# A graph network kernel: when the second table is read back, and in what order the last chunks of the second and third pass are worked

**Profiler page.** How to read it: one execution, slowest core, us unless ns; L and a number is a source line. 1 busy time by engine, 2 the same in 40 slices (tenths; PEclk the granted TensorE clock), 3 DMA queues, 4 the chain that set the end, 5 groups by cost and what they waited for, 6 DMA issues and landing times.

```text
span 1184.1 us, 17881 instructions
## 1 busy us (share of the span) xinstructions
PE 978.1 (83%) x5722; PEld 725.5 (61%) x5722; DVE 625.9 (53%) x2401; ACT 291.8 (25%) x700; POOL 812.4 (69%) x858
## 2 busy tenths in 40 slices
PE   0578989899994698999999987698888689978766
PEld 0246767677772476777777765476566467756454
DVE  7686758676732233343334355967366656433331
ACT  4220131313111122223334363011311311212212
POOL 3777777777663777776667662777777777777770
PEclk9989989999997799999999999899999889999868
DMA  8536363633334335547363333433333553333431
GB/s 276 163 109 223 109 229 107 227 113 111 103 116 157 105 116 168 178 119 237 104 221 115 112 116 126 149 105 110 112 107 113 170 158 114 112 116 105 123 115 32
DMA packets 74362, 162.86 MB, mean 138 GB/s; under 512 B 15831, under 2 KB 44566, under 8 KB 73751
## 3 DMA queue, kind: packets, MB, share of 16 engines
q0 software_dynamic: 40320, 110.15, 31.4%
q1 hardware_dynamic: 33943, 51.49, 12.7%
HBM read 135.67 MB, written 25.91 MB: 136 GB/s over the span
## 4 chain that ended last, share of the span: by engine, by line
PE 70%; DVE 13%; issue 9%; ACT 5%; DVEq 2%; DMA 1%; SPq 0%; ACTq 0%
PE dense_ps L1552 25%; PE build_ps L1523 10%; PE quad_ps L1325 8%; PE window_ps L1339 7%; DVE sel L784 4%; DVE part L938 3%; PE ps_a L1369 2%; PE ps_a L1354 2%; PE ps_c L1392 2%; PE ps_b L1417 2%; PE ps_c L1403 2%; ACT rel_t L1151 2%; PE ps_a L1417 2%; PE ps_a L1403 2%; PE ps_c L1417 2%
## 5 line engine op out<-in xcount | busy, mean ns | idle before, releaser
L583 POOL DMA_INDIRECT rows<-table_messages,msg_idx x336 | 322.4, 960 | 128.3 <-issue 101.4
L1552 PE MATMUL dense_ps<-part,hid 128*128 128x256 f32 x1400 | 340.7, 389 | 8.0 <-DVE acc L956 4.3
L583 POOL DMA_INDIRECT rows<-table_mid,src_idx x252 | 238.3, 946 | 114.4 <-issue 70.6
L583 POOL DMA_INDIRECT rows<-table_hidden,src_idx x252 | 242.3, 962 | 94.8 <-issue 87.2
L1552 PEld LDWEIGHTS dense_ps<-part,hid 128*128 128x128 f32 x1400 | 268.2, 195 | 62.4 <-issue 22.1
L805 DVE TENSOR_TENSOR acc<-window_ps,acc 128x128 f32 x210 | 60.1, 286 | 343.4 <-PE window_ps L1339 343.4
L1086 ACT ACTIVATE spread_rows<-quad_ps 128x256 f32<-128x256 f32 x210 | 80.1, 382 | 588.8 <-PE quad_ps L1325 573.0
L1325 PE MATMUL quad_ps<-rows,sel 128*32 128x256 f32 x1680 | 142.5, 412 | 96.4 <-issue 72.2
L1523 PE MATMUL build_ps<-keyed,lo_hot 128*128 128x300 f32 x504 | 180.2, 459 | 19.4 <-DVE part L938 15.6
L938 DVE TENSOR_TENSOR part<-build_ps,part 128x300 f32 x252 | 116.9, 464 | 138.4 <-PE build_ps L1523 130.9
L1339 PEld LDWEIGHTS window_ps<-spread,spread_rows 128*128 128x128 f32 x840 | 131.8, 201 | 37.8 <-ACT spread_rows L1086 19.8
(11 more groups left out here) (190 smaller groups left out, 844.5 us busy)
## 6 DMA issues: line engine op xcount, KB each, us to landing
kept_parts<-part SPq DMA_DIRECT2D x3, 3200.0 KB, 11.8
part<-kept_parts SPq DMA_DIRECT2D x15, 640.0 KB, 6.6
hid<-table_messages SPq DMA_DIRECT2D x2, 3072.0 KB
table_messages<-out_rows SPq DMA_DIRECT2D x23, 256.0 KB
rows<-table_messages,msg_idx POOLq DMA_INDIRECT x336
rows<-table_hidden,src_idx POOLq DMA_INDIRECT x252
rows<-table_mid,src_idx POOLq DMA_INDIRECT x252
nodes<-x SPq DMA_DIRECT2D x5, 640.0 KB, 7.2
```

Of the source, the lines that this page charges most:

```text
L583: pool.indirect_dma_start(rows[:, slot, s, :], None, table[p][:, :], bass.IndirectOffsetOnAxis(ap=index, axis=0))\
L1552: last = nc.tensor.matmul(dense_ps[:, k * WINDOW:(k + 1) * WINDOW], hid[:, c, k * P:(k + 1) * P], parts[own.place][:, c, :], start=(c == 0 ...
```

**Old kernel.**

- median of 3 runs: 1189.46 us
- the profiled execution, its own time: 1185.95 us
- its span: 1184.1 us
- mean granted clock of TensorE: 0.946
- TensorE busy with matmuls: 978.1 us (83%)
- GpSimd busy: 812.4 us (69%)
- VectorE busy: 625.9 us (53%)
- ScalarE busy: 291.8 us (25%)
- chain that ended last: PE 70%, DVE 13%, issue 9%, ACT 5%

**Task.**

```python
h = relu(layernorm(x))
h = segment_sum((h @ W1)[src] * weight, dst)        # pass 0
x = x + segment_sum((h @ W2)[src] * weight, dst)    # pass 1
h = relu(layernorm(x))
msg[e] = edge_nn(h[src[e]], W_rel[type[e]])         # two layers with relu
agg = segment_sum(msg, dst)                         # pass 2
i, f, g, o = split(agg @ W_ih.T + b_ih + b_hh)
hn = sigmoid(o) * tanh(sigmoid(i) * tanh(g))
out = x + mlp(hn)                                   # 256 -> 128 -> 128 -> 256
```

**Change tried.**

1. `load_mid` waits, besides what it waited for, until the five late stores of the second table have landed.
2. End of pass 1: TensorE works the product of chunk 15 (`apply`) ahead of the first relation layer of chunk 14; the other steps of the two chunks are put in another order on TensorE and ScalarE.
3. End of pass 2: the layers after the gates of the last pair (20, 21) go chunk by chunk, with chunk 20 in `quad_ps` and chunk 21 in `window_ps`, each with its own semaphore count and its own store; two of the last pair's gate products come ahead of the first layer of the pair 18, 19; the result of chunk 24 is written to `dense_ps`, so that the gate products of the pair 18, 19 need not wait until it is read.

```diff
@@ -352,6 +352,19 @@
 
             return 1 if n == PAIRS - 1 else 0
 
+        def parts_of(n, c):
+
+            if last_pair(n):
+                return [((quad_ps, window_ps)[i], i * P, rows_of(x)) for i, x in enumerate(pair_of(c))]
+            return [(ps_a[0], 0, width(c))]
+
+        def alone(c):
+
+            return c == CHUNKS - 1
+
+        def third_bank(n, c, i):
+            return dense_ps if alone(c) else (ps_b, ps_c)[i][last_pair(n)]
+
         def pair_of(c):
             return (c,) if c == CHUNKS - 1 else (c, c + 1)
 
@@ -444,6 +457,7 @@
                 for v in range(REL):
                     sp.wait_ge(mid_stored[v], 16 * (LATE // REL))
                 sp.wait_ge(group_applied, FIRST_SECOND)
+                sp.wait_ge(late_stored, 16 * (CHUNKS - LATE))
                 for a, b in LATE_PARTS:
                     sp.dma_start(hid[:, a:b, :], table[1][a * P:b * P, :].rearrange("(c p) f -> p c f", p=P))\
                         .then_inc(mid_loaded, 16)
@@ -475,7 +489,12 @@
             def store_result(n, c):
                 sp.wait_ge(y_ready, n + 1)
                 v = last_pair(n)
-                if len(pair_of(c)) == 2:
+                if v == 1:
+                    for i, x in enumerate(pair_of(c)):
+                        sp.wait_ge(y_ready, n + 1 + i)
+                        sp.dma_start(out[x * P:x * P + rows_of(x), :], out_rows[v][0:rows_of(x), i, :])\
+                            .then_inc(y_stored, 16)
+                elif len(pair_of(c)) == 2:
                     sp.dma_start(out[c * P:(c + 2) * P, :].rearrange("(r p) f -> p r f", p=P), out_rows[v][:, :, :])\
                         .then_inc(y_stored, 16)
                 else:
@@ -510,6 +529,7 @@
                     if n == 4:
                         load_messages(1)
                     store_result(n, c)
+                sp.wait_ge(y_stored, 16 * (PAIRS + 1))
             with sp.Else():
                 sp.wait_ge(edges_in, 48)
                 sp.wait_ge(msg_ready, 1)
@@ -527,7 +547,7 @@
                     if p == 2:
                         for n in range(PAIRS):
                             store_result(n, 2 * n)
-            sp.wait_ge(y_stored, 16 * PAIRS)
+                sp.wait_ge(y_stored, 16 * PAIRS)
 
         @block.gpsimd
         def _(pool):
@@ -850,22 +870,25 @@
                     .then_inc(cell_ready, 1)
 
             def lstm_out(n, c):
-                v, m = last_pair(n), width(c)
+                v = last_pair(n)
                 dve.wait_ge(cell_tanh_ready, n + 1)
                 dve.wait_ge(out_gate_ready, n + 1)
-                nc.vector.tensor_tensor(gate_o[v][:, :, 0:m], gate_o[v][:, :, 0:m], gate_g[v][:, :, 0:m], ALU.mult)\
-                    .then_inc(lstm_ready, 1)
+                for ps, a, m in parts_of(n, c):
+                    nc.vector.tensor_tensor(gate_o[v][:, :, a:a + m], gate_o[v][:, :, a:a + m],
+                                            gate_g[v][:, :, a:a + m], ALU.mult).then_inc(lstm_ready, 1)
 
             def result(n, c):
                 v = last_pair(n)
-                dve.wait_ge(mlp3_done, n + 1)
                 dve.wait_ge(nodes_ready, n + 1)
                 if v == 0 and n > 0:
                     dve.wait_ge(y_stored, n * 16)
                 for i, x in enumerate(pair_of(c)):
+                    dve.wait_ge(mlp3_done, n + 1 + i if v == 1 else n + 1)
                     last = nc.vector.tensor_tensor(out_rows[v][0:rows_of(x), i, :],
-                                                   (ps_b, ps_c)[i][v][0:rows_of(x), 0:D],
+                                                   third_bank(n, c, i)[0:rows_of(x), 0:D],
                                                    chunk_nodes(x)[0:rows_of(x), :], ALU.add)
+                    if v == 1 and i + 1 < len(pair_of(c)):
+                        last.then_inc(y_ready, 1)
                 last.then_inc(y_ready, 1)
 
             def chunk_before(p, q):
@@ -903,8 +926,8 @@
                     c, d = ORDER[2][a], ORDER[2][b]
                     lstm_out(a, c)
                     output_bias(b, d)
+                    cell_state(b, d)
                     result(a, c)
-                    cell_state(b, d)
                     lstm_out(b, d)
                     result(b, d)
 
@@ -1142,9 +1165,10 @@
                 nc.scalar.activation(hidden_t[v][:, :, 0:m], pair(ps_b[v])[:, :, 0:m], ACT.Copy)\
                     .then_inc(turned_copied, 1)
 
-            def rel_first(n, c):
+            def rel_first(n, c, relations=range(REL)):
                 v, m = lane(n), rows_of(c)
-                for r, ps in enumerate((ps_c[v], ps_b[v])):
+                for r in relations:
+                    ps = (ps_c[v], ps_b[v])[r]
                     act.wait_ge(rel1_done, REL * n + (r + 1))
                     for k in range(K):
                         q = r * K + k
@@ -1185,18 +1209,19 @@
                 nc.scalar.activation(gate_g[v][:, :, 0:m], gate_i[v][:, :, 0:m], ACT.Tanh).then_inc(cell_tanh_ready, 1)
 
             def mlp_first(n, c):
-                v, m = last_pair(n), width(c)
-                act.wait_ge(mlp1_done, n + 1)
-                nc.scalar.activation(mlp1_t[v][:, 0:m], ps_a[v][:, 0:m], ACT.Relu, bias=b1[:, 0:1])\
-                    .then_inc(mlp1_ready, 1)
+                for i, (ps, a, m) in enumerate(parts_of(n, c)):
+                    act.wait_ge(mlp1_done, n + 1 + i)
+                    nc.scalar.activation(mlp1_t[last_pair(n)][:, a:a + m], ps[:, 0:m], ACT.Relu, bias=b1[:, 0:1])\
+                        .then_inc(mlp1_ready, 1)
 
             def mlp_second(n, c):
-                v, m = last_pair(n), width(c)
-                act.wait_ge(mlp2_done, n + 1)
+                v = last_pair(n)
                 if v == 0 and n > 0:
                     act.wait_ge(mlp3_done, n)
-                nc.scalar.activation(mlp2_t[v][:, 0:m], ps_a[v][:, 2 * P:2 * P + m], ACT.Relu, bias=b2[:, 0:1])\
-                    .then_inc(mlp2_ready, 1)
+                for i, (ps, a, m) in enumerate(parts_of(n, c)):
+                    act.wait_ge(mlp2_done, n + 1 + i)
+                    nc.scalar.activation(mlp2_t[v][:, a:a + m], ps[:, 2 * P:2 * P + m], ACT.Relu, bias=b2[:, 0:1])\
+                        .then_inc(mlp2_ready, 1)
 
             def chunk_steps(p, q):
 
@@ -1234,12 +1259,13 @@
                 a, b = CHUNKS - 2, CHUNKS - 1
                 if p == 1:
                     c, d = ORDER[1][a], ORDER[1][b]
-                    rel_first(a, c)
                     deviation(b, d)
+                    rel_first(a, c, (0,))
                     norm(b, d)
-                    message_rows(a, c)
+                    rel_first(a, c, (1,))
                     copy_turned(b, d)
                     rel_first(b, d)
+                    message_rows(a, c)
                     message_rows(b, d)
                     clear(p, b, d)
                 if p == 2:
@@ -1247,12 +1273,12 @@
                     c, d = ORDER[2][a], ORDER[2][b]
                     tanh_cell(a, c)
                     gate(a, c, 2)
+                    gate(b, d, 0)
+                    gate(b, d, 1)
                     mlp_first(a, c)
-                    gate(b, d, 0)
-                    mlp_second(a, c)
-                    gate(b, d, 1)
                     tanh_cell(b, d)
                     gate(b, d, 2)
+                    mlp_second(a, c)
                     mlp_first(b, d)
                     mlp_second(b, d)
 
@@ -1404,13 +1430,15 @@
                                             stop=(k == K - 1))
                 last.then_inc(rel2_done, 1)
 
-            def gate_product(n, c, t):
+            def gate_product(n, c, t, before=None):
                 v, m = last_pair(n), width(c)
                 ps, gate = ((ps_a[v], 0), (ps_b[v], 2), (ps_c[v], 3))[t]
                 if t == 0:
                     pe.wait_ge(rows_ready, rows_copied(2))
                 if v == 0 and n > 0:
-                    pe.wait_ge((mlp2_ready, y_ready, y_ready)[t], n)
+                    pe.wait_ge((mlp2_ready, y_ready, y_ready)[t], n - 1 if t > 0 and before is not None and alone(before) else n)
+                if v == 1 and t == 2:
+                    pe.wait_ge(y_ready, ORDER[2].index(CHUNKS - 1) + 1)
                 for j in range(K):
                     col = gate * D + j * P
                     for k in range(K):
@@ -1419,25 +1447,28 @@
                 last.then_inc(gate_done, 1)
 
             def mlp_first(n, c):
-                v, m = last_pair(n), width(c)
-                pe.wait_ge(lstm_ready, n + 1)
-                for k in range(K):
-                    last = nc.tensor.matmul(ps_a[v][:, 0:m], w1[:, k, :], gate_o[v][:, k, 0:m], start=(k == 0),
-                                            stop=(k == K - 1))
-                last.then_inc(mlp1_done, 1)
+                v = last_pair(n)
+                for i, (ps, a, m) in enumerate(parts_of(n, c)):
+                    pe.wait_ge(lstm_ready, n + 1 + i)
```

(36 more changed lines are left out.)

**After the run.** Run time went down by 0.60%.

The change made the kernel faster: 1181.55 us (median of 4 runs, 1181.15 to 1183.64) against 1189.78 us for the kernel before (median of 4 runs, 1187.85 to 1191.46). The ratio is 0.9940 with a 95% interval of 0.9922 to 0.9959, which is 7.1 us (4.9 to 9.3) of 1189; the two medians themselves lie 8.2 us apart, inside that interval. The profiled execution of the kernel after took 1181.19 us.

What follows compares the result with a forecast made beforehand. The prediction took three joints that no gather or product can fill as what delays all that follows. Savings of 2.9 + 1.0 + 3.7 = 7.6 us from 1189.46 gave 1181.9 us; it predicted 1182.0 us, range 1178.0 to 1187.0.

Steps and rivals of the forecast that it cites:

- The first term: Between pass 0 and pass 1: read-back delays the second table's last store by about 3.1 us; waiting saves 2.9 us.
- the third: End of pass 2: earlier gate products, overlapping layer halves and a half-size last store save together about 3.7 us.
- the second: End of pass 1: chunk 15's product can start about 2.5 us earlier, but only about 1.0 us reaches the last store.
- The loss of clock: Shifted work granted 0.93 in place of 0.946: TensorE grows by about 17 us, kernel about 1199 us; chance of slower 0.04.
- The price I put on the collision of the read-back with the first gathers: Start of pass 1: the later read-back overlaps the first gathers more, leaving 2.9 us of the 3.1 us saving.
- The 0.80 us that a gate product waited for chunk 24's result: End of pass 2: this wait goes, 0.8 us among the about 1.7 us by which the last pair's lstm_out moves.
- The layers in halves: End of pass 2, lstm_out to last store: five dependent steps of 7.12 us take about 5.2 us as overlapping halves.
- a store half as large: End of pass 2: the last store is half as large, counted within the about 3.7 us saved there.

**Why the prediction was right in its total and wrong in its terms.**

The prediction was 1182.0 us (range 1178.0 to 1187.0) and the measured time 1181.55 us, but the three terms did not come as forecast. By the traces the parts are worth 1.1, 1.9 and 3.1 us, together 6.1 us; each alone measured 1.8, 1.8 and 2.7 us, together 6.3 us; the whole change 7.1 us (4.9 to 9.3). The forecast was 2.9 + 1.0 + 3.7 = 7.6 us. The first term was 1.8 us too large and the third 0.6, the second 0.9 too small, so the errors offset in part. That the total came within 0.5 us is partly luck: the parts as the traces have them would give 1183.4 us, and the measured interval cannot tell 6.1 from 7.6 us. The loss of clock named as the way to end slower did not come: the four runs were granted 0.941 to 0.947, against 0.946 in the profiled execution before.

**The main cause.** The time fell because three stretches that no other work could fill became shorter: the gap from the last store of the second table to the first gather of pass 1 (5.6 to 4.5 us, by the wait of the read-back), the gap from the last gather of pass 1 to the first of pass 2 (27.2 to 25.3 us, by the new order of the last two chunks), and the tail from the last gather to the end of the span (28.8 us, mean of three traces with the old end, to 25.7 us, mean of four with the new end and two stores; by the earlier gate products and the layers in halves). No engine's busy time over the whole span fell by more than 0.2 us. Each gap was measured with its part alone in the kernel, and among the traces without its part none varied by more than 0.8 us (the tail, 28.4 to 29.2 us; the two others by less than 0.1 us).

**First gap: the mechanism was wrong.** I read that the read-back of the table, issued right behind the last store, delays the landing of that store by about 3.1 us, because at the next joint, where the read-back waits, the first gather follows the store in 2.37 us. The comparison was faulty: the last store there has 128 rows, the one here 53. (The two figures also start at different events, the issue of the read-back here and that of the store there; from the end of the last store's issue it is 5.6 us here and 2.0 us there.) With the wait added alone the gap fell by 1.1 us only, and the trace then shows the store by itself, at 18 GB/s with 0.07 of the sixteen DMA engines. With the 53 rows stored as 48 and 5 the gap was 1.77 us, with the wait and without it. So 2.7 us of the gap belong to about one engine moving 53 KB, and the read-back adds 1.1 us only on top of that, while it meets a store that still moves; presumably its packets share that engine's work, which no run shows by itself. Splitting the store shortened the whole stretch between the passes by 2.3 us, as the additional store has to be issued too.

The Trainium skill (DMA: Bandwidth & Descriptors, section "Why a DMA increments its semaphore by 16 and not by 1") has the rule: such a transfer is spread over the largest number of engines up to 16 that divides the size of the slowest dimension, other than 1, on both of its sides, and it names 127 partitions as a case for one engine and 96 for sixteen. By that rule 53, a prime, gets one engine, 48 gets sixteen and 5 gets five. The trace agrees for the 53 rows, with 0.07 of sixteen engines; with 48 and 5 it shows a gap 2.7 us shorter, but not the number of engines of each.

**The price I put on the collision of the read-back with the first gathers (0.2 us) was about right.** The first quad came 1.3 us later against the last store than before (14.8 in place of 13.5 us), while the later read-back kept all DMA engines busy until about 380 us. It cost little in the end: the gathers were issued 1.1 us sooner up to the eleventh, and the third quad started 0.95 us sooner against that store than before.

**Second gap: right mechanism, too small.** I counted 1.0 of the 2.5 us by which the product of chunk 15 can start earlier, as TensorE has the same products to work through. It started 2.7 us earlier (12.75 us in place of 15.45 behind the last gather), and 1.9 us of that reached the store. TensorE has the same 58 products, but it also stood idle for 1.97 us among them: 0.68 us ahead of chunk 14's first relation layer for a sum of VectorE, and 0.82 and 0.47 us for the normalisation of chunk 15 and its copy. With the new order 0.72 us of that is left, as other products stand in those waits. A further 0.65 us is the time in which the products ran (9.83 to 9.18 us), for which no run gives the cause by itself. With this part alone the store was issued 1.82 us earlier by the trace, and the joint measured 25.34 us.

**The tail: right mechanism, one cost missed.** lstm_out of the last pair, VectorE's step that ends its gates, was to start 1.7 us earlier; counted from the last gather it starts 2.2 us earlier (16.7 us, mean of four traces, in place of 18.9). The 0.80 us that a gate product waited for chunk 24's result are gone, as forecast. The layers in halves were to take 5.2 us in place of 7.1; they took 5.25 us (4.19, 5.40, 5.42 and 5.97 us). The granted clock bears on this. From lstm_out to the last result it was 0.62 to 0.65 in the three traces with the old end (7.10 to 7.13 us), and 1.00, 0.68, 0.69 and 0.52 in the four with halves, in the order of their times above. At about the same clock (0.68 and 0.69) the halves took 5.4 us, a gain of 1.7 us; the 4.19 us in the trace of the whole change is owed in part to its clock. The kernel before, in that stretch:

```profile
1174.20:1181.30 7.10, 4.43 (x10) 2.36 (x10) 1.44 (x3) 0.95 (x2) 0.00 (x0) 0.65 0.02 5
```

I took it that a store half as large could only help. It did not: from the last result to the end of the span it is 3.8 us with two stores and 2.8 us with one before. The second store's issue took 1.20 us in the trace of the change and 0.69 to 1.59 us in the others, against 0.37 us for a single one. That is 1.0 us of the 4.1 us given back. With both chunks of the last pair stored by one transfer again, it still took 3.26 us there. So about 0.5 of the 1.0 us hangs on the second store at most, and what makes up the rest no run shows.

**The runs vary more than the terms.** The profiled execution of the kernel before, 1185.95 us, was a short one among runs from 1184.73 to 1191.59 us (29 runs); from its first gather of pass 2 to its last it took 423.5 us, and 424.4 to 426.1 us in all other kernels, though no edit acts there but on the last pairs. Inside pass 1 it is the same: from the 101st to the 201st gather it took 138.5 to 140.1 us in the eight traces, 139.0 in that of the whole change and 140.0 and 140.1 with the store in two, but also 139.8 and 140.0 with the wait alone and with the end of pass 2 alone; what sets that is not settled. So the spans of the two traces differ by 4.7 us only, and only gaps counted from an event just ahead of them give the parts.

**What to carry to other kernels.**

When a wait at a joint is explained by what runs beside it, compare it with a joint where the same transfer has the same shape: the number of rows of the last, odd-sized piece can set the landing. Look at the DMA share in that stretch: 0.06 of sixteen is one engine's worth. In a drain, order the products so that those of the other chunk fill the waits of the chunk that is last, and count the idle time of the engine rather than its work. Halving the pieces of a dependent chain shortens it, but look at what follows the last piece: here 1.0 of 4.1 us was given back there. And compare two traces of a short chain only with their granted clocks beside them.

**What the runs showed of the hardware that was not expected.**

- A store of 53 rows of 1 KB ran on about one DMA engine at 17 to 18 GB/s, and the first gather came 4.5 us after its issue; 48 and 5 rows took 1.77 us. A read-back of 2.5 MB (1920 and 640 KB) issued 0.12 us behind them did not change that: its first rows moved about 1 us after its issue, when the stores had moved.
- The granted clock in the last layers was at its upper level (2.4 GHz) throughout in the trace of the change and in part at the lower (1.2 GHz), 0.69 in the mean, in the same stretch of the kernel with the end of pass 2 alone. The stretch from lstm_out to the last result, in the kernel after:

```profile
1171.40:1175.70 4.30, 3.24 (x16) 2.16 (x16) 1.58 (x5) 1.47 (x4) 0.00 (x0) 1.00 0.20 67
```

And with the end of pass 2 alone:

```profile
1175.60:1181.10 5.50, 4.44 (x16) 3.42 (x16) 1.65 (x5) 1.47 (x4) 0.00 (x0) 0.69 0.16 52
```

The same 16 products lie in 4.3 and 5.5 us. In both, TensorE had been granted 1.00 in the ten microseconds ahead. The difference of 1.2 us between two executions of the same instructions is as large as one of the terms.
